# Longer lags and more buffers in attention and messages; weighings and sums in pairs of tiles

## The diff under test

In attention, `near` has six buffers for three, the engines' lags grow, and the order of the stages on ScalarE and TensorE is another one. In the messages, the indices have four buffers and the radial parts three (for two each), `ps_w` has four banks for two, the loads of the two are separate stages on SyncE, the loops of all engines are written out straight, and TensorE weighs two tiles, then adds two tiles up. In the output, ScalarE copies each loaded tile `tot` into `totT` with its blocks put together, and TensorE reads that copy where it read `tot` with a stride of eight before.

```diff
-        near = s.sb("near", [P, 3, U, P])
+        near = s.sb("near", [P, 6, U, P])
...
-                straight_pipeline(groups, [(0, load_records), (1, load_window)])
+                straight_pipeline(groups, [(0, load_records), (2, load_window)])
...
-                straight_pipeline(groups, [(0, gather_sorted), (2, add_window)])
+                straight_pipeline(groups, [(1, gather_sorted), (5, add_window)])
...
-                after(dve, summed, g - 2)
-                dve.tensor_tensor(near[:, g % 3, :, :], w["iota_f"][:, :].unsqueeze(1).to_broadcast([P, U, P]),
+                after(dve, summed, g - 5)
+                dve.tensor_tensor(near[:, g % 6, :, :], w["iota_f"][:, :].unsqueeze(1).to_broadcast([P, U, P]),
                                   place[:, :].unsqueeze(2).to_broadcast([P, U, P]), ALU.is_equal).then_inc(same_ready, 1)
...
-                straight_pipeline(groups, [(1, score_edges), (0, find_near), (1, weigh_values)])
+                straight_pipeline(groups, [(3, score_edges), (0, find_near), (3, weigh_values)])
...
-                straight_pipeline(groups, [(1, window_exponentials), (2, copy_window), (0, copy_turned)])
+                straight_pipeline(groups, [(1, copy_turned), (3, window_exponentials), (4, copy_window)])
...
-                straight_pipeline(groups, [(2, add_window), (1, spread_queries), (0, turn_near)])
+                straight_pipeline(groups, [(2, spread_queries), (1, turn_near), (4, add_window)])
...
-        send = s.sb("send", [P, 2, U], I32)
-        recv = s.sb("recv", [P, 2, U], I32)
+        send = s.sb("send", [P, 4, U], I32)
+        recv = s.sb("recv", [P, 4, U], I32)
         recv_row = s.sb("recv_row", [P, 2, U, P], I32)
-        y = s.sb("y", [P, 2, U, 4])
-        h3_parts = s.sb("h3_parts", [P, 2, U * P])
+        y = s.sb("y", [P, 4, U, 4])
+        h3_parts = s.sb("h3_parts", [P, 3, U * P])
...
-        ps_w = [s.ps(f"ps_w{n}", [P, 4 * MUL]) for n in range(2)]
+        ps_w = [s.ps(f"ps_w{n}", [P, 4 * MUL]) for n in range(4)]
         ps_m = [s.ps(f"ps_m{n}", [P, MW]) for n in range(2)]
-        idx_in = [s.sem(f"idx_in{b}") for b in range(2)]
-        parts_in = [s.sem(f"parts_in{b}") for b in range(2)]
+        idx_in = [s.sem(f"idx_in{n}") for n in range(4)]
+        parts_in = [s.sem(f"parts_in{n}") for n in range(3)]
...
+            def load_indices(g):
+                n = g % 4
+                after(sync, to_y_ready, g - 3)
+                after(sync, dot_ready, U * (g - 3))
+                if g >= 4:
+                    for u in range(U):
+                        sync.wait_ge(gathered[U * (g % 2) + u], 16 * (g // 2 - 1))
+                sync.dma_start(send[:, n, :], dram["src_col"][g, :, :]).then_inc(idx_in[n], 16)
+                sync.dma_start(recv[:, n, :], dram["dst_col"][g, :, :]).then_inc(idx_in[n], 16)
+                sync.dma_start(y[:, n, :, :].rearrange("p u k -> p (u k)"), dram["y"][g, :, :]).then_inc(idx_in[n], 16)
+
+            def load_parts(g):
+                n = g % 3
+                after(sync, weighed, U * (g - 2))
+                sync.dma_start(h3_parts[:, n, :], dram["parts"][g, :, :]).then_inc(parts_in[n], 16)
+
+            if windowed:
+                straight_pipeline(groups, [(0, load_indices), (1, load_parts)])
...
+            def gather_ahead(k):
+                g, u, n = k // U, k % U, k % G2
+                if u == 0:
+                    indices_in(pool, g)
+                after(pool, prods_ready, k - G2 + 1)
+                pool.indirect_dma_start(node[:, n, :, :].rearrange("p m c -> p (m c)"), None, dram["s_tab"],
+                                        bass.IndirectOffsetOnAxis(ap=send[:, g % 4, u:u + 1], axis=0)).then_inc(gathered[n], 16)
...
-                software_pipeline(pool, tiles, G2, [(0, gather), (G2, add_to_window)])
-                pool.wait_ge(scattered, 16 * tiles // U)
+                straight_pipeline(tiles, [(0, gather_ahead), (G2, add_to_window)])
+                pool.wait_ge(scattered, 16 * groups)
...
+            def products_ahead(k):
+                j, n = k % 2, k % G2
+                dve.wait_ge(weighed, k + 1)
+                after(dve, summed, k - 1)
+                wts = ps_w[k % 4][:, :].rearrange("p (w c) -> p w c", c=MUL)
...
+                straight_pipeline(tiles, [(3, receivers_ahead), (5, dots_ahead), (6, products_ahead)])
...
-                software_pipeline(act, tiles, G2, [(4, first_dot), (7, copy_group)])
+                straight_pipeline(tiles, [(4, first_dot_ahead), (7, copy_group)])
...
+            def weigh_ahead(k):
+                g, u = k // U, k % U
+                if u == 0:
+                    pe.wait_ge(parts_in[g % 3], 16 * (g // 3) + 16)
+                after(pe, prods_ready, k - 3)
+                parts = h3_parts[:, g % 3, u * P:(u + 1) * P].bitcast(F32R)
+                pe.matmul(ps_w[k % 4][:, :], parts, w["mlp4_hi"][:, :], start=True, stop=False)
+                pe.matmul(ps_w[k % 4][:, :], parts, w["mlp4_lo"][:, :], start=False, stop=True).then_inc(weighed, 1)
...
+                def weigh_pair(q):
+                    weigh_ahead(2 * q)
+                    weigh_ahead(2 * q + 1)
+
+                def add_up_pair(q):
+                    add_up_window(2 * q)
+                    add_up_window(2 * q + 1)
+
+                straight_pipeline(tiles // 2, [(3, weigh_pair), (4, add_up_pair)])
...
-                    after(sync, multiplied, t - 3)
+                    after(sync, totT_ready, 2 * (t - 3))
...
+            def copy_blocks(i, n):
+                t = 4 * i + n
+                act.wait_ge(tot_in[n], 16 * (i + 1))
+                after(act, multiplied, t - 1)
+                by_block = tot[:, n, :].rearrange("p (r k) -> p k r", k=8)
+                for half in range(2):
+                    act.copy(totT[:, n % 2, half * D:(half + 1) * D].rearrange("p (k r) -> p k r", k=4),
+                             by_block[:, half * 4:(half + 1) * 4, :]).then_inc(totT_ready, 1)
+
+            software_pipeline(act, tiles, 4, [(0, copy_blocks if windowed else copy_turned)])
...
-                if windowed:
-
-                    pe.wait_ge(tot_in[n], 16 * (i + 1))
-                    by_block = tot[:, n, :].rearrange("p (r k) -> p k r", k=8)
-                else:
-                    pe.wait_ge(totT_ready, 2 * (t + 1))
-                    by_block = totT[:, n % 2, :].rearrange("p (k r) -> p k r", k=8)
+                pe.wait_ge(totT_ready, 2 * (t + 1))
+                by_block = totT[:, n % 2, :].rearrange("p (k r) -> p k r", k=8)
```

More of the change, by code:

```diff
@@ L699, in load_records @@
                 n = g % 4
-                after(sync, place_ready, g - 3)
                 if g >= 4:
+                    sync.wait_ge(place_ready, g - 3)
                     sync.wait_ge(gathered[(g - 4) % 3], 16 * U * ((g - 4) // 3 + 1))
@@ L893, in turn_near @@
                 for u in range(U):
-                    last = pe.transpose(ps_turned[g % 2][:, u * P:(u + 1) * P], near[:, g % 3, u, :], w["ident"][:, :])
+                    last = pe.transpose(ps_turned[g % 2][:, u * P:(u + 1) * P], near[:, g % 6, u, :], w["ident"][:, :])
                 last.then_inc(turned, 1)
@@ L908, in add_window @@
                 for u in range(U):
-                    last = pe.matmul(ps_window[g % 2], near[:, g % 3, u, :], m[:, g % 2, u, :],
+                    last = pe.matmul(ps_window[g % 2], near[:, g % 6, u, :], m[:, g % 2, u, :],
                                      start=(u == 0), stop=(u == U - 1))
@@ L1166, in build_messages @@
     tiles = n_edges // P
+    groups = tiles // U
     G2 = 2 * U
@@ L1220, in load @@
                 sync.dma_start(h3_parts[:, b, :], dram["parts"][g, :, :]).then_inc(parts_in[b], 16)
-                if windowed:
-                    after(sync, place_ready, g - 1)
-                else:
-                    after(sync, row_f_ready, g - 1)
+                after(sync, row_f_ready, g - 1)
                 held(sync, passed)
@@ L1234, in load, with indices_in @@
                 sync.dma_start(y[:, b, :, :].rearrange("p u k -> p (u k)"), dram["y"][g, :, :]).then_inc(idx_in[b], 16)
[L1235 to L1242, removed]
+                sync.dma_start(recv_row[:, b, :, :].rearrange("p u j -> p (u j)"),
+                               dram["dst_row"][g, :, :].to_broadcast([P, U * P])).then_inc(idx_in[b], 16)
+            def load_indices(g):
[14 more added lines that the diff above has]
+                straight_pipeline(groups, [(0, load_indices), (1, load_parts)])
+            else:
+                software_pipeline(sync, tiles, G2, [(0, load)])
+        def indices_in(eng, g):
+            eng.wait_ge(idx_in[g % 4], 48 * (g // 4) + 48)
         def pool_program(pool, windowed):
@@ L1248, in gather @@
                 if u == 0:
-                    indices_in(pool, i, b, windowed)
+                    pool.wait_ge(idx_in[b], 64 * i + 64)
                 after(pool, prods_ready, k - G2 + 1)
```

(91 more changed lines are left out.)

2 lines of the change are left out of this document (removed).

## What the kernel has to compute

```python
# x = x + layer(relu(layernorm(x)), ...) for each of the two layers
def layer0(h, src, dst):                    # 8 heads of 32
    Q, K, V = h @ Wq + bq, h @ Wk + bk, h @ Wv + bv
    att = exp((Q[src] * K[dst]).sum(-1) / sqrt(32))      # receivers are edge_index[0] = src
    agg = segment_sum(att * V[dst], src) / segment_sum(att, src)
    return h + relu(relu(relu(agg) @ Wa + ba) @ Wf + bf)

def layer1(h, y, radial, src, dst):         # 128 channels, senders src, receivers dst
    s0, s1 = (linear of h)[src]
    w1, w2, w3, w4 = split(mlp(radial), 4)
    m0 = concat(w1 * s0 * y0, w4 * (s1 . y1) / sqrt(3))
    m1 = concat(w2 * s0 * y1, w3 * s1 * y0)
    return linear(segment_sum(m0, dst), segment_sum(m1, dst)) / 10
```

## The kernel as it stood

| | before |
|---|---|
| median of the timed runs | 6845.49 us |
| the profiled execution's own time | 6848.34 us |
| its span in the profile | 6846.8 us |
| TensorE matmul busy | 4483.7 us (65%) |
| TensorE weight load busy | 3697.5 us (54%) |
| VectorE busy | 3448.2 us (50%) |
| GpSimd busy | 2840.4 us (41%) |
| ScalarE busy | 1524.3 us (22%) |
| mean granted TensorE clock | 0.817 |

### Profiler output for the unedited kernel

One profiled execution on the slowest core, in us unless ns is written; L12 is line 12 of the kernel. 1 busy time (PEld: TensorE's weight loads), 2 busy tenths in 40 slices (PEclk: granted clock), 3 DMA queues, 4 the chain that ended last, 5 costly groups with the idle time before them and its releaser, 6 DMA issues. The chain is left out here.

```text
span 6846.8 us, 89664 instructions
## 1 busy us (share of the span) xinstructions
PE 4483.7 (65%) x21160; PEld 3697.5 (54%) x21161; DVE 3448.2 (50%) x7379; ACT 1524.3 (22%) x3205; POOL 2840.4 (41%) x2761
## 2 busy tenths in 40 slices
PE   0019877306666666666669877777777777777769
PEld 0018544204444444444449766666666666666669
DVE  8987222104444444444448755555555555555542
ACT  0003566301111111111116422222222222222220
POOL 0017777774444444444430133333333333333320
PEclk9999999757777777777779977777777777777789
DMA  1029333105555555555542355555555555555555
GB/s 37 0 71 316 111 99 101 53 1 131 129 128 130 131 128 128 131 129 129 129 108 81 99 131 130 131 133 131 133 131 130 131 134 133 131 130 134 134 139 195
DMA packets 496686, 823.02 MB, mean 120 GB/s; under 512 B 192737, under 2 KB 280994, under 8 KB 496518
## 3 DMA queue, kind: packets, MB, share of 16 engines
q0 software_dynamic: 206976, 541.27, 34.1%
q1 hardware_dynamic: 288038, 279.08, 13.1%
q10 hardware_dynamic: 1504, 0.76, 0.0%
HBM read 553.75 MB, written 267.05 MB: 120 GB/s over the span
## 5 line engine op out<-in xcount | busy, mean ns | idle before, releaser
L1252 POOL DMA_INDIRECT ms_node<-s_tab,ms_send x784 | 846.7, 1080 | 2017.3 <-DMA ms_y<-in_y 1829.6
L1445 PE MATMUL ms_ps_m<-ms_near_y,ms_prods 128*128 128x96 f32 x6272 | 1105.9, 336 | 714.9 <-DVE ms_prods L1356 714.8
L1445 PEld LDWEIGHTS ms_ps_m<-ms_near_y,ms_prods 128*128 128x128 f32 x6272 | 1092.1, 250 | 885.8 <-issue 803.5
L573 POOL DMA_INDIRECT record<-w_record,w_spot x784 | 820.9, 1047 | 679.3 <-POOLq L1659 440.6
L745 POOL DMA_INDIRECT at_rows<-kv_tab,at_record x784 | 776.0, 990 | 249.8 <-issue 249.5
L821 DVE TENSOR_TENSOR at_prod<-at_ps_q,at_rows 128x1024 f32<-128x1024 f32 x196 | 240.1, 1225 | 1133.1 <-PE at_ps_q L902 1124.6
L894 PE MATMUL at_ps_b<-w_ident,at_near 128*128 128x128 f32 x784 | 174.6, 362 | 933.2 <-DVE at_near L813 933.2
L909 PE MATMUL at_ps_b<-at_m,at_near 128*128 128x264 f32 x1568 | 701.5, 623 | 51.8 <-DVE at_m L831 50.0
L894 PEld LDWEIGHTS at_ps_b<-w_ident,at_near 128*128 128x128 f32 x784 | 112.0, 180 | 1011.8 <-DVE at_near L813 1011.8
L1373 ACT ACTIVATE ms_dot<-ms_node,ms_y 128x128 f32<-128x128 f32 x784 | 312.1, 398 | 1525.1 <-DMA ms_node<-s_tab,ms_send 1520.3
L909 PEld LDWEIGHTS at_ps_b<-at_m,at_near 128*128 128x128 f32 x1568 | 448.1, 298 | 221.6 <-DVE at_m L831 114.5
(11 more groups left out here) (170 smaller groups left out, 7848.6 us busy)
## 6 DMA issues: line engine op xcount, KB each, us to landing
msg_sum<-ms_sums POOLq DMA_DIRECT2D x196, 512.0 KB, 7.2
ms_h_parts<-parts SPq DMA_DIRECT2D x196, 256.0 KB, 6.2
att_sum<-at_sums POOLq DMA_DIRECT2D x196, 132.0 KB, 3.2
msg_sum<-w_zeros SPq DMA_DIRECT2D x50, 512.0 KB
ou_tot<-msg_sum SPq DMA_DIRECT2D x50, 512.0 KB, 3.7
parts<-pj_hT_hi SPq DMA_DIRECT2D x98, 256.0 KB, 2.1
parts<-pj_hT_lo SPq DMA_DIRECT2D x98, 256.0 KB, 2.1
at_q_window<-q_tab SPq DMA_DIRECT2D x196, 128.0 KB, 2.7
```

The costliest lines, as they stand in the source:

```text
L573: pool.indirect_dma_start(dram["record"], bass.IndirectOffsetOnAxis(ap=w["spot"][:, t:t + 1], axis=0), w["record"][:, t, :], None).then_in ...
L1252: pool.indirect_dma_start(node[:, slot, :, :].rearrange("p m c -> p (m c)"), None, dram["s_tab"], bass.IndirectOffsetOnAxis(ap=send[:, b, ...
L1445: return pe.matmul(ps_m[b][:, bass.ds(offset + first, PAD + SPAN)], prods[:, j, product, :], places, start=False, stop=(u == U - 1), skip_ ...
```

## On the chip

The kernel now needs 27.8% less time.

The kernel after the change takes 4941.12 us (median of 4 runs, 4940.25 to 4950.17), the one before 6845.43 us beside it; the ratio is 0.7223 with a 95% interval of 0.721 to 0.7235. The profiled execution has a span of 4948.0 us.

A forecast was written before the change was run, and what follows sets the result against it. Engines waiting in turn, none full, were taken to bound attention and messages, about 4,750 of 6,845 us. Savings of 700 (attention), 890 (messages) and 30 us (output) gave 5,225 us, range 5,020 to 5,500.

The forecast's parts named there:

- four index buffers: Messages: four buffers of indices take GpSimd's wait of some 7.7 us a group for the next group's indices off the path.
- three limits near 8.0 us: Messages: VectorE 7.8, TensorE about 8, DMA engines 8.0 us a group won't all be met; 9.3 us expected, 920 us saved.
- the allowance for filling: Messages: some 30 us taken off the 920 us saved, for filling, which leaves 890 us.
- GpSimd's issue as the longest term left: Attention: four gathers and one add at about 1.3 us, 6.5 us; 6.8 us a group expected, 700 us saved.
- the full clock once TensorE is dense: TensorE: about 8 us a message group once dense and at full clock; in attention 6.7 us at clock 0.75, nearer 5 at full.
- the copy on ScalarE: Output: the copy shortens TensorE's reading of a strided tile, given 30 us.
- The rival: Both phases: adds into `msg_sum` and gathers land late, GpSimd's ordered issue gives everything back, output copies add time; about 6,900 us; slower 0.02.

## Afterwards

### Why the prediction was wrong in its time, and where its mechanism held

Forecast were 5,225 us, with 5,020 to 5,500 as the range; measured were 4941.12 us, faster as forecast but 79 us below the range. Of the 284 us between forecast and measurement the messages make up 177, attention 77 and the output 30, all three to the same side.

The main cause of the measured outcome is an order in SyncE's list of loads. In the messages the small index loads of a group stood behind the load of its radial parts, which waits until TensorE has weighed the group two before. When the index loads alone were moved ahead of it in the kernel before, with all buffers, loops and waits as they were, the time fell from 6845.63 to 5897.72 us, half of the whole gain, and the message group from 13.96 to 9.14 us. With that order and its waits put back in the kernel after (and its tiles weighed singly), the group was at 13.03 us. The second cause is attention's longer lags with six buffers for `near`: 10.25 to 6.26 us a group, 777 us in all.

- **The messages: why the wait went.** The prediction said that four index buffers take GpSimd's wait for the indices off the path. The wait did go, but the buffers weren't what removed it: with the indices held back again to two groups, and the rest of the change kept, the kernel took 5090.18 us and the group 9.14 us, though GpSimd again waited 2.7 us a group for them, and pairs with four banks undone alone gave 5000.0 us and 8.70 us a group (both on a chip where the kernel before took 6894.25 us). Both undone at once left 9.07 us. The failed step is to take the wait for the index DMA as a lack of buffers; it was the chain "last weighing, radial parts 0.2 us later, indices some 1 us later", which closed into a round of 14 to 15 us through VectorE and TensorE. The split into two load stages, which the prediction passed over, puts the indices ahead of the parts; that order alone, in the kernel before, gave 940 of the 1,067 us. The third buffer of the radial parts lets them wait a group less as well; what it would give without the order wasn't tried.
- **The messages: the size.** It forecast 9.3 us a group, as three limits near 8.0 us wouldn't all be met; measured were 8.49 us. This is the largest mis-sized term: 890 us forecast, 1,067 measured, of which 147 us lie in the time of a group (4.7 us saved forecast, 5.47 measured) and 30 in the allowance for filling. VectorE is 1413.92/1580 = 0.89 busy and TensorE 0.94 at the full clock, so the slack of 1.3 us over 8.0 was in truth 0.5. The 30 us set aside for filling didn't show: from the fill of the padding of `near_y` to the first load of the output the stage fell by 1,069 us, as its groups did.
- **Attention: the mechanism held, the size was off.** It named GpSimd's issue as the longest term left. With one more fill on GpSimd in each group the group grew by 1.45 us (0.84 us for the fill itself, the rest in a longer fourth gather), while 0.69 us more on VectorE cost 0.2 us. It sized that floor at 6.5 us from 1.3 us an issue and added 0.3 us; the add follows the fourth gather without the 0.3 us between issues (1.00 us from start to start, not 1.3), so the five issues take 6.26 us, and the group took just that. So 0.54 x 196 = 106 us of the gain were left out, of which 0.15 x 196 = 29 us came back because it started from 10.4 us where 10.25 was right (700 forecast, 777 measured).
- **TensorE's clock.** It counted on the full clock once TensorE is dense, and that is what came: 0.75 to 0.94 in attention, 0.78 to 1.00 in the messages. The Trainium skill, TensorE: Matmul & The Clock Gate, section HAM oscillation, says that a kernel whose matmul bursts are parted by waits falls back to the slow clock again and again; the traces agree, with 3.7 us waits at 0.78 and 0.2 us waits at 1.00.
- **The output.** It gave the copy on ScalarE 30 us; the output became 60 us shorter (the change has nothing else there but the wait that frees a tile; the copy wasn't undone alone). Weight loads from rows with a stride of eight values took 335 ns in the mean, from the copy 198 ns (granted clock 0.99 and 0.95), and 190.7 us of weight loading became 96.7. The Trainium skill, SBUF — State Buffer, section Door 1: The DMA port swizzle, has 16-byte lines in SBUF, with a penalty for an access that crosses to a new one; 32 bytes from value to value is such a pattern, and the two rows agree with it.
- **The rival** said that adds and gathers would land so late under load that GpSimd's issue gives everything back. The share of the DMA engines rose from 0.57 to 0.83 and a gather's median landing from 3.7 to 5.2 us, but none of the busy engines stood for it: in 1,200 us of the messages GpSimd waited 3.7 us for adds and VectorE 1.0 us for gathers. ScalarE, at 0.41 busy, waited 216.5 us for adds and 44.9 us for gathers.

### What to carry to other kernels

A wait that a profile puts down to a DMA is a question about when that DMA was issued: look on the issuing engine at what stood in front of it in its list, before buffers are added. A cheap load that others need early shouldn't stand behind a large one that waits for a consumer; moving one block of code gave half of this gain with no memory. Where a stage's issue is a serial floor (four gathers and an add, 6.26 us here), the group time follows it closely once the round through the other engines comes apart, so little slack should be added to it.

### What the runs showed of the hardware that was not expected

- The busy share of the DMA engines isn't a fixed cost of the bytes. A message group cost 0.57 x 13.96 = 8.0 us of it before at 132 GB/s and 0.83 x 8.49 = 7.0 us after at 219 GB/s, while the kernel before with the indices issued first had 0.86 x 9.14 = 7.9 us at 201 GB/s. The 8.0 us that the prediction took for a limit of the DMA engines was none: it fell to 7.0.
- A record on GpSimd can begin before the one ahead of it ends. The same fill of 128x1024 stands with 0.94 us in the set-up and with 1.39 us in the median behind an add in attention, but there it begins 0.42 us before the add's record ends, and the next gather starts only 0.84 us later than without it. What a piece of work costs is read from start to start, not from its duration.
- The small load landed later where it followed the large one: `ms_send` landed after 4.3 us in the median right behind the radial parts (kernel before, 4000 to 4900 us, DMA engines 0.57 busy) and after 2.7 us when issued ahead of them, though the engines were busier there (0.86). The Trainium skill, DMA: Bandwidth & Descriptors, section Issuing engines are not separate DMA queues, says that DMAs started by ScalarE, SyncE or GpSimd run on the same 16 DMA engines and interleave there; the two medians fit that, but no run here shows it by itself.

```profile
ms_send<-in_src_col SPq DMA_DIRECT2D x64, 2.0 KB, 4.3
```

```profile
ms_send<-in_src_col SPq DMA_DIRECT2D x98, 2.0 KB, 2.7
```
